# Four transposes that add up in one bank, two banks for the first recurrence, and a new plan of slots

### What is the reference?

```python
x = x + rnn(x, h0=cond, L0)        # h = tanh(h @ Wh + x_t @ Wx + b), 64 steps
x = x + attention(x, cond, L1)     # below
x = x + lstm(x, h0=cond, L2)       # 64 steps, four gates
x = x + rnn(x, h0=cond, L3)        # 64 steps

# attention: 16 heads of 64
q, k = x @ WQ + bQ, x @ WK + bK
ak, av = cond @ WK + bK, cond @ WV + bV             # one key and value of the condition ("relay")
K = concat([ak, k[t-1], k[t], k[t+1]]); V = concat([av, k[t-1], k[t], k[t+1]])
att = (softmax(q . K / sqrt(64)) * V).sum() @ WO + bO
```

### Which lines change?

- For the first three half chunks (SUMMED_BY_PE = 3) VectorE's three additions are left out. TensorE transposes each of the three mix tiles and then the relay's tile into the same bank, and only the first transpose of the bank starts it, so the bank holds the sum.
- RNN 0 writes odd steps below TWO_BANKS = 36 into the bank that RNN 3 uses later. The seed of step t then waits for the tanh of step t - 2, not t - 1.
- The hidden state's first product and the first projection of x go into the same banks, so that the first tanh reads what is kept from them, with no addition and no seed.
- The key of step 0 has no projection of its own: its eight columns stand in the unused first eight of the condition's tile, and a sign per partition goes with them.
- The copies out of the projections of x and the high parts of WK and WQ move from ScalarE to VectorE.
- Near the end two steps of RNN 3 share a slot, and there is one slot less (107).
- PLAN is a new table: the chunk 0 keys are in slots 28 to 36 (18 to 26 before), and more of the work is in slots 40 and 41.

```diff
+TWO_BANKS = 36
+SUMMED_BY_PE = 3
-SLOTS = T + RNN3
+SLOTS = T + RNN3 - 1
...
     "keys": (
-        18.01, 18.02, 18.03, 19.00, 19.01, 19.03, 22.00, 22.03, 24.02, 24.04, 26.00, 26.04,
-        36.01, 38.02, 38.04, 38.06, 40.04, 40.05, 40.08, 40.17, 40.19, 41.01, 41.08, 41.09,
+        28.04, 29.00, 29.01, 29.04, 30.00, 30.02, 33.00, 34.00, 34.01, 35.02, 36.00, 36.02,
+        40.12, 40.13, 41.02, 41.03, 41.04, 41.05, 41.81, 42.00, 42.02, 42.03, 42.04, 44.01,
...
     "queries": (
-        18.05, 20.00, 20.02, 20.04, 20.05, 20.06, 25.01, 25.02, 25.04, 26.02, 26.03, 29.01,
-        39.00, 39.02, 39.03, 39.04, 39.05, 40.11, 41.15, 41.16, 41.24, 41.30, 41.44, 41.46,
+        31.01, 31.02, 32.00, 32.01, 34.02, 34.03, 38.02, 39.04, 39.05, 40.05, 40.06, 40.07,
+        41.19, 41.21, 41.22, 41.25, 41.26, 41.28, 43.02, 43.03, 43.04, 44.04, 44.05, 45.00,
...
+    "turn_parts": (40.15, 40.16, 40.17, 41.12, 41.13, 41.14, 46.00, 46.02, 47.03,),
...
-    "hi_wk": (0.00, 3.01, 7.00, 8.01,),
+    "hi_wk": (0.00, 0.01, 0.02, 1.00,),
-    "relay_key": (13.04, 16.06,),
-    "key0": (11.00, 15.03,),
+    "relay_key": (23.04, 25.04,),
...
+        def wide_alone(t):
+            return wide_other if t % 2 and t < TWO_BANKS else wide_hid0
+
         def ps_hid(l, t):
-            return ps_pair[:, :, of_pair(t)] if l else ps_hid0
+            return ps_pair[:, :, of_pair(t)] if l and t != T - 2 else ps_hid0 if l else wide_alone(t)[:, :, 0]
+
+        def rnn3_steps(slot):
+            n = slot - RNN3
+            return [n] if 0 <= n < T - 3 else [T - 3, T - 2] if n == T - 3 else [T - 1] if n == T - 2 else []
...
-                after(nc.scalar.activation(ps_pair if l else ps_hid0, xs, ACT.Copy), rnn_h[l], t).then_inc(rnn_seeded[l], 1)
+                free = t if l or t > TWO_BANKS else t - 1
+                after(nc.scalar.activation(ps_pair if l else ps_hid(0, t), xs, ACT.Copy), rnn_h[l], free).then_inc(rnn_seeded[l], 1)
...
+            def turn_part(u, j):
+                if j == 0:
+                    wait_for_bank(pe, t_users, t_read, ("att", u + 2))
+                pe.wait_ge(mix_done, J * u + j + 1)
+                for f in range(FC):
+                    last = nc.tensor.matmul(ps_t[:, f * P:(f + 1) * P], mix[:, j, f * P:(f + 1) * P], identity,
+                                            start=(j == 0 and f == 0), stop=False, is_transpose=True, skip_group_check=True)
+                last.then_inc(parts_turned, 1)
+
             def turn_att(v):
                 n, h = divmod(v, 2)
-                wait_for_bank(pe, t_users, t_read, ("att", v))
+                summed = 2 <= v < 2 + SUMMED_BY_PE
...
-                    last = nc.tensor.matmul(ps_t[:, f * P:(f + 1) * P], src[:, f * P:(f + 1) * P], identity, start=True, stop=True,
+                    last = nc.tensor.matmul(ps_t[:, f * P:(f + 1) * P], src[:, f * P:(f + 1) * P], identity, start=not summed, stop=True,
                                             is_transpose=True, skip_group_check=True)
```

More of the change, by code:

```diff
@@ L52 @@
     "keys": (
[4 rows of a table removed]
[4 rows of a table added]
     ),
     "keep_keys": (
[L59 to L62, removed]
+        30.03, 36.05,
+        41.20, 44.03,
+        52.07, 55.07,
+        67.09, 68.14,
     ),
-    "fold": (40.00, 40.01, 69.00, 83.04,),
+    "fold": (40.24, 54.11, 59.01, 78.03,),
     "seed_q": (
[L66 to L69, removed]
+        30.05, 37.01,
+        41.08, 41.84,
+        49.00, 56.01,
+        64.03, 71.01,
@@ L94 @@
+        56.13, 66.01,
+        72.10, 77.04,
     ),
     "exponential": (
[L96 to L99, removed]
+        39.06, 40.31,
+        42.01, 51.03,
+        57.00, 66.04,
+        73.01, 78.00,
     ),
     "normalise": (
[L102 to L105, removed]
+        39.07, 40.33,
+        42.05, 51.05,
+        57.15, 66.05,
+        73.06, 78.01,
     ),
     "weigh": (
-        27.01, 28.00, 29.00, 37.01, 37.02, 37.03,
@@ L118 @@
+        45.01, 52.00,
+        57.16, 68.08,
+        73.07, 79.00,
     ),
     "add_mixes": (
[L120 to L123, removed]
+        1.02, 1.03, 7.00, 20.00, 28.01, 37.02,
+        37.03, 44.02, 48.02, 53.04, 53.06, 53.08,
+        58.00, 64.00, 65.01, 68.09, 68.10, 68.11,
+        74.00, 75.00, 76.00, 81.01, 81.02, 81.03,
@@ L124 @@
     ),
+    "turn_parts": (40.15, 40.16, 40.17, 41.12, 41.13, 41.14, 46.00, 46.02, 47.03,),
     "turn_att": (
[L126 to L129, removed]
+        40.18, 41.15,
+        48.00, 54.08,
+        66.00, 69.04,
+        77.00, 82.00,
     ),
     "split_att": (
[L132 to L135, removed]
+        40.19, 41.16,
+        48.03, 54.09,
+        66.02, 69.05,
+        77.02, 82.01,
@@ L170 @@
-        86.07, 87.08,
+        41.65, 41.78,
+        56.08, 57.07,
+        72.09, 73.16,
+        86.08, 87.08,
     ),
     "turn_gates": (
-        41.47, 41.66,
-        57.02, 57.23,
-        72.01, 73.02,
+        41.66, 41.80,
+        57.08, 57.09,
+        73.00, 73.19,
         87.00, 88.00,
@@ L178 @@
     "keep_gate_x": (
[L179 to L182, removed]
+        41.69, 41.82,
+        57.10, 57.24,
+        73.10, 73.24,
+        87.06, 88.01,
     ),
     "project_x2": (
[L185 to L188, removed]
+        41.49, 41.50,
+        56.10, 56.11,
+        71.04, 71.07,
+        85.01, 85.02,
     ),
     "keep_x2": (
-        41.42, 41.43,
-        56.12, 56.13,
-        71.04, 71.16,
@@ L221 @@
[L221 to L241, removed]
+        41.62, 41.64,
+        56.15, 56.16,
+        72.00, 72.04,
+        86.02, 86.07,
+    ),
+    "add_h0": (41.90,),
+    "project_x0": (0.03, 1.01, 11.01, 13.00, 16.00, 18.00, 20.01, 21.00,),
+    "keep_x0": (1.04, 1.05, 13.01, 13.02, 18.01, 18.02, 21.01, 23.01,),
+    "hi_wk": (0.00, 0.01, 0.02, 1.00,),
+    "lo_wk": (2.01, 7.01, 9.00, 11.00,),
@@ new lines @@
+    "hi_wq": (4.00, 6.00, 10.00, 16.01,),
+    "lo_wq": (8.00, 14.00, 17.00, 20.02,),
+    "hi_wo": (24.00, 25.00, 25.02, 31.00,),
+    "lo_wo": (26.00, 27.00, 29.03, 32.03,),
+    "hi_lx": (23.02, 23.03, 24.02, 33.03,),
+    "lo_lx": (23.03, 28.03, 35.00, 38.00,),
+    "hi_lh": (41.41, 41.47, 41.48, 41.59,),
+    "lo_lh": (41.60, 41.61, 41.63, 41.70,),
+    "hi_rnn3": (41.23, 41.79,),
+    "lo_rnn3": (41.76, 41.88,),
+    "less_first": (2.00,),
+    "hi_cond": (3.00,),
+    "lo_cond": (12.00,),
@@ new lines @@
+    "relay_key": (23.04, 25.04,),
+    "relay_nk": (23.05, 25.05,),
+    "relay_value": (24.01, 30.04,),
+    "relay_d": (24.04, 30.06,),
+    "relay_turn": (26.01, 32.02,),
+    "relay_hi": (29.02, 32.05,),
+    "relay_lo": (29.05, 33.01,),
+    "relay_out": (36.04, 36.06, 37.05, 37.06, 39.00, 39.01, 40.04, 40.11,),
+    "relay_fold": (40.23,),
+    "relay_keep": (40.21,),
+    "relay_turned": (40.22,),
+    "double": (21.02, 30.01,),
+    "rows3": (23.00, 25.03, 28.00,),
+    "turn3": (40.28,),
@@ L242 @@
+    "largest3": (40.29,),
+    "spread3": (41.00,),
+    "scales3": (41.17,),
+    "rows2": (31.03, 32.04, 39.03, 41.27,),
+    "turn2": (41.29,),
+    "largest2": (41.36,),
+    "spread2": (41.39,),
+    "scales2": (41.40,),
+    "cond16": (41.51,),
+    "h0_lstm": (41.77,),
+    "h0_rnn3": (41.89,),
+    "prime": (28.02,),
 }
@@ L450, in due @@
                 each = len(PLAN[name]) // CHUNKS
-                parts += [(at, name, i // each, i % each) for i, at in enumerate(PLAN[name]) if int(at) == slot and here(name, i)]
+                parts += [(at, name, i // each, i % each) for i, at in enumerate(PLAN[name])
+                          if int(at) == slot and here(name, i) and not (name == "add_mixes" and i < 3 * SUMMED_BY_PE)]
             return [part[1:] for part in sorted(parts)]
@@ L586, in _ @@
                     move_keys(c, h)
+                    if c == 0 and h == 1:
+                        fill_relay_value()
                     if c == CHUNKS - 1 and h == 1:
                         pad_behind()
-                r = step_of(slot, RNN3)
                 for a, b in STORES:
-                    if r == b - 1:
+                    if b - 1 in rnn3_steps(slot):
                         sp.wait_ge(x4_done, b)
@@ L709, in seed_rnn @@
             def seed_rnn(l, t):
-                if l == 1 and t % PAIR:
+                if l == 1 and t % PAIR and t < T - 1:
                     return
+                if l == 1 and t == T - 2:
+                    act.wait_ge(rnn_h[0], T)
                 c, s = divmod(t, CHUNK)
                 if t == 0:
-                    act.wait_ge(h0_added[l], 1)
+                    act.wait_ge(h0_added[1], 1)
+                if l == 0 and t == 1:
+                    act.wait_ge(x0_kept, KT)
                 if l == 0 and t in x0_from:
@@ L844, in _ @@
             load_constants()
-            for m in range(KT):
-                keep_x0(0, m)
-            seed_rnn(0, 0)
+            keep_first_x()
+            seed_rnn(0, 1)
             for slot in range(SLOTS):
```

(79 more changed lines are left out.)

243 lines of the change are left out of this document (122 added, 121 removed), and 24 rows, old and new, of the table PLAN.

### What does the profiler show before the change?

How to read it: one execution, slowest core, us unless ns; L and a number is a source line. 1 busy time by engine, 2 the same in 40 slices (tenths; PEclk the granted TensorE clock), 3 DMA queues, 4 the chain that set the end, 5 groups by cost and what they waited for, 6 DMA issues and landing times.

```text
span 287.3 us, 14565 instructions; the slowest of 8 cores (283.2 to 287.3 us)
## 1 busy us (share of the span) xinstructions
PE 234.6 (82%) x5465; PEld 204.6 (71%) x5465; DVE 191.1 (67%) x772; ACT 186.4 (65%) x795; POOL 49.2 (17%) x143
## 2 busy tenths in 40 slices
PE   0786999877888687999977899897788998777773
PEld 0775655565666577899967889786688997777773
DVE  1414459989988977786777788588878544344442
ACT  2276787667538677767967874577665668556653
POOL 0023332133300022431103220100010110001111
PEclk9999999979999979999999999999979999999998
DMA  6992663120022000002200004100000000000000
GB/s 170 294 335 95 191 245 119 35 74 2 1 75 75 2 3 6 5 3 79 75 5 20 6 6 118 40 3 2 24 3 5 3 6 2 23 5 6 2 19 7
DMA packets 6462, 15.73 MB, mean 55 GB/s; under 512 B 1280, under 2 KB 2688, under 8 KB 5624
## 3 DMA queue, kind: packets, MB, share of 16 engines
q1 hardware_dynamic: 6248, 14.68, 16.2%
q10 hardware_dynamic: 144, 0.11, 0.3%
HBM read 10.07 MB, written 0.52 MB: 37 GB/s over the span
## 4 chain that ended last, share of the span: by engine, by line
PE 49%; DVE 18%; ACT 14%; issue 12%; DMA 3%; SPq 1%; DVEq 1%; ACTq 0%; POOL 0%; POOLq 0%
PE ps_gfi L1344 15%; PE ps_rnn L1312 10%; PE ps_k L1248 5%; ACT hid_rnn L728 3%; ACT tanh_cell L754 3%; DVE cell_gates L1042 3%; DVE terms L1040 3%; PE ps_q L1280 3%; ACT cell_gates L744 3%; PE ps_og L1344 2%; PE ps_q L1248 2%; DVE score L1097 2%; ACT hid_rnn L726 2%; DVE h_lstm L1049 2%; DMA rnn_w<-rnn_in 2%
## 5 line engine op out<-in xcount | busy, mean ns | idle before, releaser
L608 POOL TENSOR_TENSOR X<-X,hid_rnn 128x16 f32<-128x16 f32 x128 | 42.3, 331 | 230.0 <-ACT hid_rnn L728 229.5
L1344 PE MATMUL ps_gfi<-h_lstm,wh_lo 128*128 128x40 f16 x756 | 29.7, 181 | 25.8 <-DVE h_lstm L1049 21.2
L1344 PEld LDWEIGHTS ps_gfi<-h_lstm,wh_lo 128*128 128x128 f16 x756 | 23.9, 97 | 34.2 <-DVE h_lstm L1049 28.4
L1344 PE MATMUL ps_gfi<-h_lstm,wh_hi 128*128 128x40 f16 x1512 | 48.2, 180 | 0.0
L726 ACT ACTIVATE hid_rnn<-ps_rnn,tanh_scale 128x16 f16<-128x16 f32 x128 | 33.9, 265 | 21.2 <-PE ps_rnn L1312 20.6
L1312 PE MATMUL ps_rnn<-hid_rnn,r_hi 128*128 128x40 f16 (+1 forms) x1008 | 47.2, 186 | 0.5 <-DVE hid_rnn L1034 0.4
L1344 PEld LDWEIGHTS ps_gfi<-h_lstm,wh_hi 128*128 128x128 f16 x1512 | 42.9, 96 | 0.0
L744 ACT ACTIVATE cell_gates<-ps_gfi,tanh_scale 128x48 f32<-128x48 f32 x64 | 19.1, 299 | 35.4 <-PE ps_gfi L1344 35.0
L1312 PE MATMUL ps_rnn<-hid_rnn,r_lo 128*128 128x40 f16 (+1 forms) x504 | 34.5, 187 | 9.2 <-ACT ps_rnn L721 8.4
L1034 DVE TENSOR_TENSOR hid_rnn<-hid_rnn 128x16 f16<-128x16 f32 x128 | 23.3, 183 | 24.6 <-ACT hid_rnn L728 24.3
L1312 PEld LDWEIGHTS ps_rnn<-hid_rnn,r_hi 128*128 128x128 f16 x1008 | 37.0, 99 | 0.7 <-DVE hid_rnn L1034 0.7
(11 more groups left out here) (178 smaller groups left out, 529.1 us busy)
## 6 DMA issues: line engine op xcount, KB each, us to landing
key_here<-key_next SPq DMA_DIRECT2D x8, 240.0 KB
key_before<-key_next SPq DMA_DIRECT2D x8, 224.0 KB
stage_a<-wk_in SPq DMA_DIRECT2D x1, 1024.0 KB, 8.2
stage_b<-wq_in SPq DMA_DIRECT2D x1, 1024.0 KB, 11.2
stage_c<-wv_in SPq DMA_DIRECT2D x1, 1024.0 KB, 14.6
key_next<-lstm_x_in SPq DMA_DIRECT2D x1, 1024.0 KB, 18.2
stage_a<-wo_in SPq DMA_DIRECT2D x1, 1024.0 KB, 7.2
stage_b<-lstm_h_in SPq DMA_DIRECT2D x1, 1024.0 KB, 5.8
```

What stands on the lines that cost most here:

```text
L608: nc.gpsimd.tensor_tensor(xs, xs, hid[l][:, t % 2], ALU.add).then_inc(x_done[l], 1)
L1344: last = nc.tensor.matmul(to[:, i], w[:, k, half, cc * P:(cc + 1) * P], spread(state[:, k], WIDE), start=start and i == 0 and k == 0, stop ...
```

### How long did it take before?

| | |
|---|---|
| time, median of 3 (lowest to highest) | 294.85 us (287.36 to 294.9) |
| the profiled execution's own time | 289.03 us |
| its span | 287.3 us (cores: 283.2 to 287.3) |
| TensorE matmuls busy | 234.6 us, 82% |
| VectorE busy | 191.1 us, 67% |
| ScalarE busy | 186.4 us, 65% |
| GpSimd busy | 49.2 us, 17% |
| chain that ended last | TensorE 49%, VectorE 18%, ScalarE 14%, issue 12% |
| first product of the LSTM with its own hidden state | 98.6 us |

### What did the forecast say?

Opening bound first by RNN 0's chain and TensorE, then VectorE; afterwards TensorE. Opening 3 to 5 us shorter, start and end 1 to 2, about 1.5 back: about 4 us less, from 287.4 to 283 us, range 278 to 289.

### Did it help?

Slower: a run takes 0.59% more time than it did.

The kernel after takes 289.7 us (median of 7 runs, 288.3 to 291.0), the kernel before 287.9 us. The ratio is 1.0059 with a 95% interval of 1.0035 to 1.0082: slower by 0.6%, a small change but a clear one. Two of the first three runs of the kernel before, with times near 295 us, fell in a slower state of the chip, and all ratios here are of fast runs. The profiled execution took 291.0 us, the longest of the seven; its span is 289.4 us, and its cores lie 6.5 us apart (282.9 to 289.4), where they lay 4.1 us apart before (283.2 to 287.3).

What follows compares the result with a forecast made beforehand.

Steps and rivals of the forecast that it cites:

- opening 3 to 5 us shorter: Opening, 98.6 of the 287.3 us: VectorE loses additions and gains copies, later keys eat much; net 3 to 5 us shorter.
- six additions of 0.68 us, 4.1 us: Opening, VectorE: six additions of 0.68 us leave it, 4.1 us, called what counts.
- Nearly all while it has room: VectorE takes over the copies of WK, WQ and x, an estimated 5 us, nearly all while it has room.
- eats much of the gain: Opening: chunk 0's keys move ten slots back, expected no earlier in time, which eats much of the gain; no size given.
- the 1.5 us that the prediction had for work pushed behind the opening: After the opening: half a query projection and nine transposes on a nearly full TensorE give about 1.5 us back.
- The rival of 290 us: Opening: later keys idle VectorE before slot 28 and pile work behind it; 3 us longer, about 290 us; no own chance.
- The start: Start-up: it loses a seed and an addition, an estimated 1 us.
- the tail: End of the kernel: one slot is saved, an estimated 1 us.
- A lone step: RNN 0 step with nothing else between: 1.50 us, estimated 0.4 us less with the seed off the chain.
- the 14 us: RNN 0's 36 steps with two banks: not 14 us gained, as most have other TensorE work or VectorE behind them.

### Why was the prediction wrong?

Forecast were 283 us, about 4 us faster, between 278 and 289; measured were 289.7 us against 287.9 us, 0.6% slower.

**The main cause.** The program is cut into slots, one step of RNN 0 in each, and the LSTM can begin only behind slot 41; what comes before is the opening. The change shortens RNN 0's chain, and step 40 came 8.6 us earlier (73.2 to 64.6 us in the median core). But slots 40 and 41 then took 10.7 us more (21.2 to 31.9 us), so the LSTM began 2.1 us later. The opening ends when the attention's work on TensorE and VectorE is through, in the order of their queues, and the change took nothing off it in sum: behind step 17 VectorE has 49.5 us of work before and 50.8 us after on core 1. The parts, as ratios to the kernel before: a second bank for RNN 0 alone 0.990; with the summing on TensorE too, still 0.990; all other code of the change with the old table of slots (one new copy issued earlier) 0.998; with the new table, the kernel after, 1.006. So two banks bring 1.0%, the summing nothing, and the rest of the code and the new table take back 0.7% and 0.8%. With the intervals of the runs, 0.2 to 0.3% to either side each, both losses are estimated to about 0.4%. The order in which the parts are added matters, as the summing shows below.

**The failed step: "opening 3 to 5 us shorter".** The opening became 2.1 us longer (94.4 to 96.5 us in the median core). It was argued from VectorE, over 9 of 10 us busy, so that each addition taken from it would count in full: six additions of 0.68 us, 4.1 us. In the old table, where that was read, with the second bank in place, moving them took VectorE's busy time to the LSTM from 64.9 to 62.1 us, and the LSTM began 1.3 us later on the same core. A busy share of 0.90 to 0.94 did not mean that VectorE's work set the time: TensorE was busy 0.83 to 0.88 of the same stretches and got the transposes (1.3 us more work), two groups of which, 1.5 and 1.3 us, stood in the chain that ended last, while VectorE stood 5.8 us for tanhs of RNN 0 instead of 2.2.

**In the new table the same additions do count.** Put back on VectorE in the changed kernel, they made it 295.8 us, with the LSTM 4.3 us later, though with a lower clock of TensorE behind step 40 as well (0.76 against 0.89). The forecast's price of 4.1 us is near that, but in a table in which the attention of chunk 0, the first 16 time steps, stands on the path behind step 40.

**"Nearly all while it has room", for the copies moved to VectorE.** They took 3.2 us for WK and WQ and 3.3 us for x, 6.5 us against the estimated 5, and all but one came before 40 us. But the weights' low parts and the relay's work then came behind step 17, where they had partly come ahead of it: VectorE's work behind step 17 did not shrink.

**The table, which "eats much of the gain".** It was named, but no number for it stood in the sum, and the 3 to 5 us were kept. With the old table and the same code (and the copy of the relay's value issued earlier) the LSTM began at 94.0 us, not 96.5, and the rest took 182.3 us, not 183.8, each in one profiled execution: 2.5 us in the opening and 1.5 us behind it. In the timed runs, of which the profiled one of the changed kernel is the longest, it is 2.2 us of the time in sum. The second part is the size of the 1.5 us that the prediction had for work pushed behind the opening, though the whole change has only 0.7 us more there than the kernel before. Which entries of the table cost the 2.5 us is open. It is not the late slot of chunk 0's keys alone: with chunk 0's attention and the relay four slots earlier the kernel took 291.5 us.

**The rival of 290 us** had the later keys pile VectorE's work up behind slot 28, with the opening 3 us longer. Its time came true, and much of its picture: on core 1 VectorE is busy 25.3 of 31.5 us between steps 17 and 40, before 30.3 of 32.5, and has 25.5 us of work behind step 40 where it had 19.2. But the later keys by themselves are not shown as the cause, as the run with them four slots earlier was no faster.

**Start, step, end.** The start was 1.8 us shorter (estimated 1), the tail 0.5 us (estimated 1). A lone step went from 1.50 to 1.17 us, 0.33 us against the 0.4 estimated. What two banks bring by themselves, 2.8 us, was about a fifth of the 14 us that 36 such steps would be; the prediction was right not to count them.

**What it did not see: TensorE's clock and the spread of the cores.** In the changed kernel three cores leave the low clock near 28 us and five only at 37 to 40 us. The LSTM begins at 93.2 to 93.7 us on the three, about 1 us earlier than in the median core before, and at 96.0 to 98.6 us on the five. So with the early rise the opening is shorter by about 1 us, not by 3 to 5, and with the late one it is longer; even on the three, slots 40 and 41 take 31.3 us. The reported time is that of the slowest core, and after the change the cores lie 5.3 us apart in the mean of the timed runs, before 3.0 to 3.4 us; their fastest cores are alike (283.0 us, and 282.9 to 283.1 us). So a part of the 0.6% is spread. How much of the missing gain the clock holds stays open: with four idle matmuls in each empty early slot the changed kernel took 287.2 us and the kernel before 285.4 us, but in the changed kernel TensorE then paused for up to 3.1 us near 31 to 35 us and five cores fell to the low level again. On the three cores that did not, the LSTM began at 90.6 to 92.9 us, against a median of 93.8 us in the kernel before with such matmuls.

### What carries over to other kernels?

When two engines are nine and over eight tenths busy in a stretch and feed each other in turn, work taken from one and given to the other may move the wait and not the end, as it did here in the old order; ask what the receiving engine's queue holds there before counting the freed time. Shorten a recurrence only as far as the work queued between its steps is short too, and look for the lead at the next place where everything must meet, here slots 40 and 41. Apply a large change part by part against the old order: here one part gave the kernel 1% and the rest took more than that back. And look in the trace at what a control itself adds: idle matmuls meant only to keep TensorE busy also made it pause.

### What did the runs show of the hardware?

**The clock at the start is low for 28 to 40 us, and the column does not show it.** In the kernel after, core 0, eight products of a step take 0.56 us up to about 40 us, and later 0.46 us or less. Four products of a projection of x take 1.20 us up to there, and 0.69 us on core 3 at 31 us. The granted clock reads 1.00 from 20 to 36 us on core 0 all the same. In the later stretch from 74 to 78 us, where it reads 0.57, products of 512 columns start 0.43 us apart; at 80 us, where it reads 1.00, 0.23 us apart. At 28 us in the kernel after:

```profile
28.38 0.39 PE L1350 MATMUL ps_rnn<-hid_rnn,r_lo 128*128 128x56 f16 x4
28.59 0.56 PE L1350 MATMUL ps_rnn<-hid_rnn,r_hi 128*128 128x56 f16 x8
29.60 0.34 PE L1350 MATMUL ps_rnn<-hid_rnn,r_lo 128*128 128x56 f16 x4 [0.46 <-ACT hid_rnn L747]
```

and with four extra matmuls behind each step that has no other TensorE work:

```profile
28.07 0.26 PE L1351 MATMUL ps_rnn<-hid_rnn,r_lo 128*128 128x56 f16 x4 [0.23 <-ACT hid_rnn L748]
28.17 0.46 PE L1351 MATMUL ps_rnn<-hid_rnn,r_hi 128*128 128x56 f16 x8
29.09 0.26 PE L1351 MATMUL ps_rnn<-hid_rnn,r_lo 128*128 128x56 f16 x4
```

A step then takes 1.02 us (28.07 to 29.09) against 1.22 (28.38 to 29.60), or 1.17 for a step alone. The Trainium skill, page "TensorE: Matmul & The Clock Gate", section "Seeing it yourself", warns that the clock events of a trace are not fully to be trusted and should be checked against other evidence; by that rule, the trace agrees: the durations show the low level, the column does not. The Trainium skill, on the same page "TensorE: Matmul & The Clock Gate", section "Wait — 56ns, not 53.3ns?", has 426.7 ns from start to start for 512 columns at the low level and 215.7 ns at the high one. This case's 0.43 us agrees with the first, and its 0.23 us is a little above the second.

**Work that nobody reads made a kernel faster.** It was 0.7% in the kernel before and 0.8% in the kernel after, from four matmuls of 128 columns in each empty slot of the first 30. In the kernel after without them the cores rose to the full level at different times, three of them near 28 us and five between 37 and 40 us (one of the five was up from 30 to 33 us), and the five were the ones whose LSTM began latest (96.0 to 98.6 us against 93.2 to 93.7).

**The same work also made TensorE pause.** In the kernel after with these matmuls it stood for 1.2 to 3.1 us on seven of eight cores, in the midst of them and with nothing in the profile that it waited for; in the kernel before with them there was no such pause. On core 1 it stood for 2.85 us up to 35.2 us, and the granted clock was 0.57 from 36 to 40 us. The cause of the pause is open.

**A copy of 32 KB held VectorE for 4.9 us.** With the change's code and the old table of slots, it stood in one queue behind five other copies (two of 224 and 240 KB, three of 16 KB), each of which took 0.6 to 0.9 us to issue, so that its own issue began at 57.0 us, 3.7 us after the first one's; VectorE went on at 59.6 us, 1.9 us after the issue had ended.
